# Count stage of a graph kernel: one-hots of eight segments per VectorE instruction, one register load per 24 segments, and segment tables laid over 125 partitions

## The chip, the cores and the metric

The kernel runs on one core of a Trainium2 chip. The metric is the device time of one execution in microseconds (us), as the median of several runs of the same program. Before the change that median is 5984.74 us.

## The reference, cut to what matters

There are 3125 nodes with 128 features each and 100,000 edges, sorted by destination. Four graph layers run in a row: an attention sum over edges, a transformer-like block, a message block and three mean-aggregating convolutions. Several of them only need to know how often each pair of nodes is joined:

```python
edge_index = jnp.stack([src, dst])
# layer 1: agg = segment_sum(msg[dst], src)
# layer 3, three times:
msg = x[src]
agg = jax.ops.segment_sum(msg, dst, num_segments=n)
deg = jax.ops.segment_sum(jnp.ones((src.shape[0],), x.dtype), dst, num_segments=n)
h_neigh = agg / jnp.maximum(deg, 1.0)[:, None]
```

Such a sum is the product of the features with a dense matrix of edge counts, 3125 by 3125. The kernel builds that matrix once, in both orientations, and the change is in how it is built.

## The kernel before, in words

Nodes are cut into `NB` = 25 blocks of 128. Edges lie in tiles of 128 (`J` = 832 tiles at most), one edge to a partition. The program is a row of stages. Each ends with a barrier over all engines, and inside one each engine runs an order of its own, written out by hand, with semaphores between them. The stages that matter here, in order:

1. `rank_stage` (L299) finds a place for each edge in two orders, by destination and by source.
2. `attention_stage` (L1056) works through the tiles in destination order. Beside it GpSimd (POOL) writes the edge ids in source order to DRAM with indirect DMAs, one for each of 782 columns. This is `IdScatter` (L279): the scatters need nothing of the stage they run in, so they are dealt out over three stages, columns 0 to 359 in the attention stage, 360 to 439 in the segment stage and 440 to 781 in the count stage (L1856, L1863, L1864). A stage can't end before its scatters have landed.
3. `segment_stage` (L654) makes tables. A segment is the part of one tile whose edges fall into one pair of blocks (destination block, source block); there are `NBK` = 625 pairs and at most `SEG` = 1408 segments. For each segment it needs the pair and the tile. It finds them by counting, for each segment number, how many pairs start at or before it: the starts lie as a grid of 25 by 25 on 25 partitions, and for each of three chunks of up to 512 segment numbers a loop over the 25 columns compares (VectorE, `past`, L784) and sums over the partitions on TensorE (L707 to L711). VectorE then derives tables from the sums (L787 to L797). After that the keys are transposed, and for each chunk they are spread to the segments by a product with one-hots of the tile number (L803, L729, L812).
4. `counts_stage` (L815) adds up the count matrix. VectorE makes for each segment a one-hot of source and one of destination, 128x128 bf16 each (L853, L854), in groups of `G` = 4 segments, with a ring of `Q` = 4 groups. Ahead of each group it copies the group's keys to a small tile (L844, L845). TensorE multiplies the two one-hots both ways (L881, L883), and adds into one of 16 places in PSUM whose address comes from a register. Its loop body covers 16 segments: it loads 16 addresses (L870) and 4 bounds (L871) into registers. As soon as the two blocks that share a PSUM bank are complete, ScalarE (ACT) copies the bank out and zeroes it (L895, L897), with a register load for every eight such banks, and SyncE (SP) stores the bank with three DMAs (L918, L922), over a ring of 4 output tiles. There are 313 banks to drain; below, "drain" means one of them.
5. `slots_stage` (L1262) reads the ids in source order back from DRAM.

Of the kernel before, what the change touches and what calls it, by code (L numbers as in the profile page):

```python
# [5 lines left out]
ALU = mybir.AluOpType  # L6
# [23 lines left out]
SEG = 1408  # L30
# [4 lines left out]
STEP = Q * G  # L35

J = -(-2 * ((E + NB * (2 * P - 1)) // (2 * P)) // STEP) * STEP
LOOPS = J // STEP
SEG_LOOPS = SEG // STEP
# [614 lines left out]
def segment_stage(k, o, ids):  # L654
# [6 lines left out]
    chunks = [(x, min(512, SEG - x)) for x in range(0, SEG, 512)]  # L661
    tiles = [(x, min(P, J - x)) for x in range(0, J, P)]
    R = slice(0, NB)
    with ExitStack() as c:
# [3 lines left out]
        change = k.sb("sg_change", [P, NB], BF16, c)  # L668
        past = k.sb("sg_past", [NB, 4, 512], BF16, c)
# [12 lines left out]
        with k.block() as block:  # L682
            @block.sync
            def _(sp):
                sp.wait_ge(laid, 3)
                sp.dma_start(k.seg_ends[0:1, :].rearrange("a (d s) -> a d s", d=NB), whole[R, 3, :]).then_inc(flat, 16)
                sp.wait_ge(flat, 16)
# [8 lines left out]
            def _(pe):  # L696
# [4 lines left out]
                for x, (at, w) in enumerate(chunks):  # L701
                    if x >= 2:
                        pe.wait_ge(taken, x - 1)
                    for s in range(NB):
                        n = x * NB + s
                        pe.wait_ge(pasts, n + 1)
                        pe.matmul(pc[:, x % 2, 0, 0:w], k.ones_h[R, :], past[:, n % 4, 0:w], start=(s == 0), stop=(s == NB - 1))  # L707
                        mm = pe.matmul(pc[:, x % 2, 1, 0:w], change[R, s:s + 1].to_broadcast([NB, P]), past[:, n % 4, 0:w],
                                       start=(s == 0), stop=(s == NB - 1))
                        if s == 0:  # L710
                            mm = pe.matmul(pc[:, x % 2, 2, 0:w], k.ones_h[R, :], past[:, n % 4, 0:w], start=True, stop=True)  # L711
                        mm.then_inc(summed, 1)
# [21 lines left out]
            def _(act):  # L734
# [4 lines left out]
                for x, (at, w) in enumerate(chunks):  # L739
                    act.wait_ge(expanded, x + 1)  # L740
                    act.copy(k.seg_lo[:, at:at + w], px[:, 1, 0:w]).then_inc(out_a, 1)

            @block.vector
            def _(dve):
# [24 lines left out]
                link(dve.tensor_tensor(change[R, 0:1], val[R, 0:1], px[R, 0, 1:2], ALU.subtract))  # L769
# [8 lines left out]

                for x, (at, w) in enumerate(chunks):
                    for s in range(NB):  # L780
                        n = x * NB + s
                        if n >= 4:
                            dve.wait_ge(summed, n - 3)
                        dve.tensor_scalar(past[:, n % 4, 0:w], iota_seg[R, at:at + w], start[R, s:s + 1], None, ALU.is_ge  # L784
                                          ).then_inc(pasts, 1)
                    dve.wait_ge(summed, (x + 1) * NB)
# [5 lines left out]
                    groups = slice(at // G, (at + w) // G)  # L792
# [3 lines left out]
                    dve.tensor_scalar(k.seg_at[0:1, at:at + w], slot_i[:, 1, 0:w], 2 * P, None, ALU.mult)  # L796
                    dve.tensor_scalar(k.seg_free[0:1, groups], slot_i[:, 0, 0:w].rearrange("a (n g) -> a n g", g=G)[:, :, G - 1], 2, 2,  # L797
                                      ALU.mult, ALU.add)
# [9 lines left out]
                for x, (at, w) in enumerate(chunks):  # L808
# [3 lines left out]
                    dve.tensor_tensor(k.seg_src[:, at:at + w], px[:, 0, 0:w], negsb[:, at:at + w], ALU.add).then_inc(out_v, 1)  # L812


def counts_stage(k, by_block, by_far, ids):  # L815
# [3 lines left out]
    onehots, staged, accumulated, freed, kept, cleared = (k.sem("ct_" + s) for s in (  # L819
        "onehots", "staged", "accumulated", "freed", "kept", "cleared"))  # L820
    stored = [k.sem(f"ct_stored{p}") for p in range(Q)]
    pairs = -(-NBK // 2)
    with ExitStack() as c:
        src_hot = k.sb("ct_src_hot", [P, Q, G, P], BF16, c)
        src_key = k.sb("ct_src_key", [P, Q, G], F32, c)
        dst_key = k.sb("ct_dst_key", [P, Q, G], F32, c)
        dst_hot = k.sb("ct_dst_hot", [P, Q, G, P], BF16, c)
        zeros = k.sb("ct_zeros", [P, 512], F32, c)
        out = k.sb("ct_out", [P, Q, 2, 2, P], F32, c)
        slots = k.ps("ct_slots", [P, 8 * 512], c)  # L830
        with k.block() as block:
# [5 lines left out]
            def _(dve):  # L837
# [3 lines left out]
                def keys_of(n, s):  # L841
                    if not isinstance(n, int) or n >= Q:
                        dve.wait_ge(onehots, n - Q + 1)
                    dve.tensor_copy(src_key[:, s, :], k.seg_src[:, ds(n * G, G)])  # L844
                    dve.tensor_copy(dst_key[:, s, :], k.seg_lo[:, ds(n * G, G)]).then_inc(staged, 1)  # L845
# [12 lines left out]
                keys_of(0, 0), keys_of(1, 1), keys_of(2, 2), keys_of(3, 3)  # L858
                body(0)
                with dve.Fori(1, SEG_LOOPS - 1) as i:  # L860
                    body(i)
                body(SEG_LOOPS - 1)
# [1152 lines left out]
```

## Time and profile before

| | us |
|---|---|
| median of 3 runs | 5984.74 (5984.13 to 5985.23) |
| the profiled execution | 5980.49 |
| its span, first to last instruction | 5978.7 |
| attention stage | 1122 to 1741 |
| segment stage | 1742 to 1876 |
| count stage | 1876 to 2574 |

Busy shares of the whole span are PE 68%, VectorE (DVE) 60%, ACT 26% and POOL 53%. They are means over some forty stages with different limits, so the stages that the change touches have to be read alone. Times in the rows are us from the start of the span. A label that ends in q, as PEldq, is the engine's sequencer, which handles registers, branches and waits. In a line of the timeline the first number is the start, the second the duration, and the brackets hold the idle time of that engine ahead of it with what ended it.

### The profile page before, as it was taken

The numbers are of one execution on the slowest core, as the hardware profiler recorded it, in microseconds if no ns is written. First come the engines' busy times: TensorE is split into PE (matmuls) and PEld (weight loads), VectorE is DVE, ScalarE is ACT, GpSimd is POOL, SyncE is SP. The second block draws the span as 40 slices with busy tenths as digits, with TensorE's granted clock in tenths as the row PEclk, the third lists the DMA queues.
The fourth block names the chain that finished last, engine by engine and source line by source line (L and its number), as shares of the span: only waits on it lengthen the run. The fifth ranks groups of instructions, "written<-read, shape, count | busy, mean of one in ns | idle before, by whom it ended". The sixth has DMA issues, their size and how long they took to land. (4 is left out here: it accounts for less than half of the span.)

```text
span 5978.7 us, 108483 instructions
## 1 busy us (share of the span) xinstructions
PE 4054.4 (68%) x27840; PEld 3339.3 (56%) x27841; DVE 3606.1 (60%) x11532; ACT 1572.5 (26%) x4579; POOL 3146.9 (53%) x3236
## 2 busy tenths in 40 slices
PE   4333333299987556538577777764899999949775
PEld 3222222299963444434466666664788888835333
DVE  7444444388886888866677777775544444450123
ACT  2000000299950356620111111111233333310000
POOL 1777777677426773000277777750677777710000
PEclk9955555599976555559788888876999999979888
DMA  7121111322200245517122222240223233336643
GB/s 226 53 54 54 52 54 52 67 54 52 52 26 15 78 120 146 159 41 264 54 77 76 77 77 77 77 61 11 73 77 77 76 77 77 76 43 246 241 177 141
DMA packets 597905, 536.15 MB, mean 90 GB/s; under 512 B 315474, under 2 KB 531278, under 8 KB 584990
## 3 DMA queue, kind: packets, MB, share of 16 engines
q1 hardware_dynamic: 481182, 370.32, 20.6%
q0 software_dynamic: 116608, 164.52, 10.8%
q8 instruction: 45, 0.74, 0.0%
q14 instruction: 70, 0.57, 0.0%
HBM read 389.07 MB, written 145.43 MB: 89 GB/s over the span
## 5 line engine op out<-in xcount | busy, mean ns | idle before, releaser
L1283 POOL DMA_INDIRECT es_rows<-table_kv,es_far x832 | 813.6, 978 | 876.2 <-ACT es_far L1277 648.0
L1283 POOL DMA_INDIRECT ms_rows<-table_a,ms_far x832 | 812.6, 977 | 457.4 <-ACT ms_far L1277 235.4
L275 POOL DMA_INDIRECT rows_by_dst<-rk_rows,at x782 | 757.5, 969 | 351.1 <-issue 237.8
L275 POOL DMA_INDIRECT ids_by_src<-src_meta,at x782 | 760.6, 973 | 279.2 <-issue 246.3
L440 PE MATMUL rk_po<-rk_rhs,rk_oht 128*128 128x200 f32 x400 | 203.1, 615 | 619.2 <-DVE rk_m L592 619.2
L881 PE MATMUL ct_slots<-ct_src_hot,ct_dst_hot 128*128 128x128 bf16 x1408 | 366.6, 285 | 283.3 <-issue 160.6
L440 PEld LDWEIGHTS rk_po<-rk_rhs,rk_oht 128*128 128x128 f32 x400 | 102.5, 317 | 642.0 <-DVE rk_m L592 524.0
L1040 PE MATMUL es_sums<-es_rows,es_woh 128*128 128x193 f32 x1664 | 425.3, 412 | 0.0
L1601 DVE TENSOR_SCALAR ms_oht<-ms_nodes,iota_col 128x512 bf16<-128x512 f32 x208 | 156.1, 751 | 380.1 <-PE ms_nodes L1047 378.3
L608 DVE TENSOR_TENSOR rk_weighed<-rk_rows,att_m 128x512 f32<-128x512 f32 x100 | 69.8, 698 | 520.1 <-DMA rk_rows<-in_edge_attr 520.1
L853 DVE TENSOR_SCALAR ct_src_hot<-iota_h,ct_src_key 128x128 bf16<-128x128 bf16 x1408 | 363.3, 263 | 32.2 <-PE ct_slots L883 22.1
L854 DVE TENSOR_SCALAR ct_dst_hot<-iota_h,ct_dst_key 128x128 bf16<-128x128 bf16 x1408 | 370.6, 267 | 0.0
L883 PE MATMUL ct_slots<-ct_dst_hot,ct_src_hot 128*128 128x128 bf16 x1408 | 366.5, 285 | 0.0
L1040 PEld LDWEIGHTS es_sums<-es_rows,es_woh 128*128 128x128 f32 x1664 | 364.1, 246 | 0.6 <-issue 0.6
L881 PEld LDWEIGHTS ct_slots<-ct_src_hot,ct_dst_hot 128*128 128x128 bf16 x1408 | 146.4, 104 | 368.5 <-issue 347.4
L1375 PE MATMUL es_lane<-ident,es_below 128*128 128x128 f32 x416 | 118.3, 373 | 305.9 <-DVE es_below L1458 305.8
L1562 PE MATMUL ms_phid<-ms_ft,w1c 128*128 128x128 f32 x1664 | 323.7, 276 | 0.0
L1563 PE MATMUL ms_phid<-ident,ms_rows 128*128 128x128 f32 x1664 | 323.5, 276 | 0.0
L1141 PE MATMUL at_score<-ident,at_rows 128*128 128x128 f32 x1664 | 301.7, 303 | 0.0
L953 PE MATMUL sg_gs_sums<-sg_gs_rows,A 128*128 128x512 f32 (+1 forms) x700 | 274.4, 555 | 32.5 <-DMA sg_gs_rows<-count_src 32.5
L1564 PE MATMUL ms_phid<-ms_oht,b_parts 128*128 128x256 bf16 x1248 | 243.5, 276 | 74.0 <-DMA ms_rows<-table_a,ms_far 70.8
L1113 ACT ACTIVATE at_square<-iota_row,at_rows 128x128 bf16<-128x128 f32 x832 | 265.1, 389 | 85.0 <-DMA at_rows<-rows_by_dst 83.2
(463 smaller groups left out, 10285.3 us busy)
## 6 DMA issues: line engine op xcount, KB each, us to landing
sg_gs_rows<-count_src SPq DMA_DIRECT2D x75, 1600.0 KB, 6.2
count_src<-ct_out SPq DMA_DIRECT2D x625, 64.0 KB
gs_rows<-count_dst SPq DMA_DIRECT2D x25, 1600.0 KB, 6.1
count_dst<-ct_out SPq DMA_DIRECT2D x312, 128.0 KB
rows_by_dst<-blank_row SPq DMA_DIRECT2D x1, 28288.0 KB
at_rows<-rows_by_dst SPq DMA_DIRECT2D x208, 136.0 KB
ms_feat<-rows_by_dst SPq DMA_DIRECT2D x208, 128.0 KB
rk_rows<-in_edge_attr SPq DMA_DIRECT2D x390, 64.0 KB
```

The costliest lines, as they stand in the source:

```text
L275: pool.indirect_dma_start(table, bass.IndirectOffsetOnAxis(ap=at[0:lanes, place:place + 1], axis=0), rows[0:lanes], None).then_inc(sent, 16)
L440: pe.matmul(both, oht[:, s, g, :], rhs[:, s % 2, g].rearrange("p t q s -> p (t q s)"), start=True, stop=False)
L853: dve.tensor_scalar(src_hot[:, s, g, :], k.iota_h[:], src_key[:, s, g:g + 1], None, ALU.is_equal)
L854: ins = dve.tensor_scalar(dst_hot[:, s, g, :], k.iota_h[:], dst_key[:, s, g:g + 1], None, ALU.is_equal)
L881: pe.matmul(slots[:, ds(at, P)], dst_hot[:, s, g, :], src_hot[:, s, g, :], start=False, stop=True, skip_group_check=True)
L883: pe.matmul(slots[:, ds(at + P, P)], src_hot[:, s, g, :], dst_hot[:, s, g, :], start=False, stop=True, skip_group_check=True).then_inc(acc ...
L953: mm = pe.matmul(sums[:, h:h + w], x[:, b, 0:D], rows[:, b % 3, h:h + w], start=(b == 0), stop=(b == NB - 1))
L1040: mm = pe.matmul(sums(g // 2), oh(g), rows(g), start=(g % 2 == 0), stop=(g % 2 == 1))
L1141: mm = pe.matmul(tile, rows[:, s, g, SCORE:SCORE + 1].to_broadcast([P, P]), k.ident[:], start=False, stop=True)
L1283: pool.indirect_dma_start(rows[:, s, g, 0:table.shape[1]], None, table, bass.IndirectOffsetOnAxis(ap=far[:, s, g:g + 1], axis=0)).then_inc ...
L1562: pe.matmul(tile, k.w1c[:, t, :], ft[:, s, q, :], start=False, stop=False)
L1563: pe.matmul(tile, rows[:, s, 2 * q + t, :], k.ident[:], start=False, stop=False)
```

## The change

- In the count stage a group is `GC` = 8 segments and the ring has `CQ` = 3 groups. One VectorE instruction makes all 16 one-hots of a group: an is_equal of a broadcast row of numbers (bf16) and a broadcast key (f32), 128 x 2048 outputs in bf16. The two keys of a segment lie side by side in a new table `seg_key`, and the copies of keys are gone.
- TensorE's loop body covers 24 segments instead of 16, and takes its 24 addresses and 3 bounds with one load of 27 registers from one table, `seg_words`.
- `SEG` is 1416, so 59 loop bodies instead of 88.
- In the segment stage the 625 starts are laid out as 125 partitions by 5. They are written to DRAM with the changes of tile, and read back, by three small DMAs; the loop over 25 columns becomes one of 5 columns and one more comparison over the old 25 partitions. Chunks have 480 segment numbers instead of 512.
- The scatters are dealt out anew: 475, 60 and 247 instead of 360, 80 and 342.

```diff
-SEG = 1408
+SEG = 1416
+GC = 8
+CQ = 3
+SEG_LOOPS = SEG // (CQ * GC)
+WORDS = CQ * GC + CQ
...
-def segment_stage(k, o, ids):
+def segment_stage(k, o, ids, flat_dram):
-    chunks = [(x, min(512, SEG - x)) for x in range(0, SEG, 512)]
+    chunks = [(x, min(SW, SEG - x)) for x in range(0, SEG, SW)]
+    F = 5
+    RF = slice(0, NBK // F)
...
-                sp.wait_ge(laid, 3)
+                sp.wait_ge(laid, 4)
+                sp.dma_start(flat_dram[0:1, :].rearrange("a (d s) -> (a d) s", d=NB), start[R]).then_inc(reloaded, 16)
+                sp.dma_start(flat_dram[1:2, :].rearrange("a (d s) -> (a d) s", d=NB), change[R]).then_inc(reloaded, 16)
+                sp.wait_ge(reloaded, 32)
+                sp.dma_start(spread_out[:], flat_dram.rearrange("t (p j) -> p t j", j=F)).then_inc(reloaded, 16)
...
-                    for s in range(NB):
-                        n = x * NB + s
+                    for j in range(F + 1):
+                        n = x * (F + 1) + j
                         pe.wait_ge(pasts, n + 1)
...
+                        if j < F:
+                            pe.matmul(pc[:, x % 2, 0, 0:w], k.ones_h[RF, :], past[:, n % 4, 0:w], start=(j == 0), stop=(j == F - 1))
+                            mm = pe.matmul(pc[:, x % 2, 1, 0:w], change_h[:, j:j + 1].to_broadcast([NBK // F, P]), past[:, n % 4, 0:w],
+                                           start=(j == 0), stop=(j == F - 1))
+                        else:
+                            mm = pe.matmul(pc[:, x % 2, 2, 0:w], k.ones_h[R, :], past[R, n % 4, 0:w], start=True, stop=True)
...
+                dve.wait_ge(reloaded, 48)
+                dve.tensor_copy(change_h[:], spread_out[:, 1, :]).then_inc(shaped, 1)
+                dve.wait_ge(shaped, 1)
...
 def counts_stage(k, by_block, by_far, ids):
...
                 def body(i):
-                    for p in range(Q):
-                        for n, s, _ in group(i, p, loops=SEG_LOOPS):
-                            reuse(dve, accumulated, n, Q, each=G)
-                            dve.wait_ge(staged, n + 1)
-                            for g in range(G):
-                                dve.tensor_scalar(src_hot[:, s, g, :], k.iota_h[:], src_key[:, s, g:g + 1], None, ALU.is_equal)
-                                ins = dve.tensor_scalar(dst_hot[:, s, g, :], k.iota_h[:], dst_key[:, s, g:g + 1], None, ALU.is_equal)
-                            ins.then_inc(onehots, 1)
-                            if not isinstance(n, int) or n + Q < Q * SEG_LOOPS:
-                                keys_of(n + Q, s)
+                    for p in range(CQ):
+                        for n, s, _ in group(i, p, loops=SEG_LOOPS, ring=CQ):
+                            reuse(dve, accumulated, n, CQ, each=GC)
+                            dve.tensor_tensor(hot[:, s].rearrange("p g t e -> p (g t) e"), over_blocks(k.iota_h[:], [P, 2 * GC, P]),
+                                              wide(k.seg_key[:, ds(n * GC, GC), :].rearrange("p g t -> p (g t)"), 2 * GC, [P, 2 * GC, P]),
+                                              ALU.is_equal).then_inc(onehots, 1)
...
-                    pe.load(registers, k.seg_at[0:1, ds(i * Q * G, Q * G)])
-                    pe.load(until, k.seg_free[0:1, ds(i * Q, Q)])
+                    pe.load(words, k.seg_words[0:1, ds(i * WORDS, WORDS)])
...
-                    for s in range(Q):
-                        pe.wait_ge(onehots, i * Q + s + 1)
+                    for s in range(CQ):
+                        pe.wait_ge(onehots, i * CQ + s + 1)
                         pe.wait_ge(freed, free[s])
-                        for g in range(G):
+                        for g in range(GC):
...
-        attention_stage(k, by_dst, sum0, even0, IdScatter(k, by_src, "ia", 0, 360))
+        attention_stage(k, by_dst, sum0, even0, IdScatter(k, by_src, "ia", 0, 475))
...
-        segment_stage(k, by_dst, IdScatter(k, by_src, "ic", 360, 440))
-        counts_stage(k, count_dst, count_src, IdScatter(k, by_src, "id", 440, FULL + 1))
+        segment_stage(k, by_dst, IdScatter(k, by_src, "ic", 475, 535), flat_dram)
+        counts_stage(k, count_dst, count_src, IdScatter(k, by_src, "id", 535, FULL + 1))
```

## Rows read from the trace of the kernel before

**Rows 1.** Windows by stage: us; busy us (instructions) by engine; PEclk; DMA share; GB/s.

```profile
1742.00:1876.00 134.00, 104.37 (x255) 40.69 (x255) 66.18 (x160) 4.25 (x10) 88.16 (x82) 0.64 0.02 1
1876.00:2574.00 698.00, 411.94 (x2816) 292.96 (x2816) 604.25 (x3521) 357.90 (x626) 328.89 (x342) 0.50 0.43 118
```

**Rows 2.** Waits in the count stage: us in total, times, longest.

```profile
PEld ct_slots L881 <- issue: 347.4, 352, 9.0
PE ct_slots L881 <- DVE ct_dst_hot L854: 75.0, 107, 8.4
```

**Rows 3.** Timeline of PEld over one loop body of the count stage.

```profile
1992.80 0.10 PEld L881 LDWEIGHTS ct_slots<-ct_src_hot,ct_dst_hot 128*128 128x128 bf16 x1 [2.60 <-issue]
1992.92 0.10 PEld L883 LDWEIGHTS ct_slots<-ct_dst_hot,ct_src_hot 128*128 128x128 bf16 x1
...
1994.02 0.10 PEld L881 LDWEIGHTS ct_slots<-ct_src_hot,ct_dst_hot 128*128 128x128 bf16 x1 [0.21 <-issue]
...
1998.18 0.10 PEld L883 LDWEIGHTS ct_slots<-ct_dst_hot,ct_src_hot 128*128 128x128 bf16 x1
2001.03 0.10 PEld L881 LDWEIGHTS ct_slots<-ct_src_hot,ct_dst_hot 128*128 128x128 bf16 x1 [2.75 <-issue]
```

**Rows 4.** Register loads by source line: ns min/median/max (16, 4 and 16 registers).

```profile
L870 PEldq TENSOR_LOAD <-seg_at x88: 1102/1268/1614, 1875.5 to 2561.6; - x88
L871 PEldq TENSOR_LOAD <-seg_free x88: 329/360/561, 1877.0 to 2563.2; - x88
L1022 PEldq TENSOR_LOAD <-src_block_i x27: 344/1597/1607, 2939.8 to 3999.2; - x27
```

**Rows 5.** Timeline of DVE: the same group, one loop body apart.

```profile
2406.30 0.26 DVE L853 TENSOR_SCALAR ct_src_hot<-iota_h,ct_src_key 128x128 bf16<-128x128 bf16 x1 [0.33 <-PE ct_slots L883]
...
2414.03 0.26 DVE L853 TENSOR_SCALAR ct_src_hot<-iota_h,ct_src_key 128x128 bf16<-128x128 bf16 x1 [0.33 <-PE ct_slots L883]
```

**Rows 6.** Groups by form: VectorE instructions with two inputs; busy us, mean ns.

```profile
L1289 DVE TENSOR_TENSOR ms_oh<-iota_row,dst_lo 128x512 f32<-128x512 f32 x208 | 142.7, 686 | 0.5 <-issue 0.5
L1713 DVE TENSOR_TENSOR B<-B,col 128x3200 f32<-128x3200 f32 x4 | 14.0, 3492 | 0.1
```

**Rows 7.** Windows over stretches of the count stage, columns as in Rows 1.

```profile
1888.00:2160.00 272.00, 160.34 (x1098) 114.01 (x1096) 239.25 (x1380) 94.15 (x161) 205.38 (x215) 0.50 0.30 78
2160.00:2318.00 158.00, 93.72 (x642) 66.63 (x641) 138.58 (x804) 91.54 (x160) 114.26 (x119) 0.50 0.50 134
2318.00:2571.00 253.00, 153.25 (x1048) 108.99 (x1048) 215.21 (x1289) 171.90 (x306) 0.00 (x0) 0.50 0.55 158
```

**Rows 8.** Timeline of SP's queue where it issues without a break.

```profile
2421.25 0.43 SPq L918 DMA_DIRECT2D count_dst<-ct_out  x1
...
2422.73 0.43 SPq L918 DMA_DIRECT2D count_dst<-ct_out  x1
```

**Rows 9.** Timelines of SP and DVE in the segment stage, start to end of its counting.

```profile
1749.47 0.87 SPq L686 DMA_DIRECT2D seg_ends<-sg_whole  x1
...
1752.12 1.80 DVE L784 TENSOR_SCALAR sg_past<-sg_iota,sg_grid 25x512 bf16<-25x512 f32 x4
...
1774.63 0.69 DVE L787 TENSOR_SCALAR sg_part<-sg_pc 128x512 f32<-128x512 f32 x1 [2.91 <-PE sg_pc L708]
...
1779.02 1.26 DVE L784 TENSOR_SCALAR sg_past<-sg_iota,sg_grid 25x512 bf16<-25x512 f32 x3
...
1826.80 5.62 DVE L803 TENSOR_SCALAR sg_hot<-sg_tile,sg_tcol 128x512 f32<-128x512 f32 x14
```

**Rows 10.** Timelines: POOL's last scatter, and DVE's last work, of the attention stage.

```profile
1581.54 0.96 POOL L275 DMA_INDIRECT ids_by_src<-src_meta,at  x1 [0.30 <-issue]
...
1740.27 0.18 DVE L1249 TENSOR_TENSOR at_own<-at_last_shift,at_own 128x25 f32<-128x25 f32 x1
```

**Rows 11.** POOL beside DVE: timeline of the segment stage; lines of the message stage.

```profile
1826.49 6.76 POOL L275 DMA_INDIRECT ids_by_src<-src_meta,at  x1 [0.30 <-issue]
...
L1283 POOL DMA_INDIRECT ms_rows<-table_a,ms_far x832 | 812.6, 977 | 457.4 <-ACT ms_far L1277 235.4 <-issue 222.0
```

More of the change, by code:

```diff
@@ L667, in segment_stage @@
         grid = k.sb("sg_grid", [P, 10, NB], F32, c)
-        change = k.sb("sg_change", [P, NB], BF16, c)
-        past = k.sb("sg_past", [NB, 4, 512], BF16, c)
+        change = k.sb("sg_change", [P, NB], F32, c)
+        spread_out = k.sb("sg_spread_out", [NBK // F, 2, F], F32, c)
+        change_h = k.sb("sg_change_h", [NBK // F, F], BF16, c)
+        past = k.sb("sg_past", [NBK // F, 4, 512], BF16, c)
         tile = k.sb("sg_tile", [P, SEG], F32, c)
@@ L777, in _ @@
                 dve.wait_ge(keyed, 3)
+                dve.wait_ge(reloaded, 48)
+                dve.tensor_copy(change_h[:], spread_out[:, 1, :]).then_inc(shaped, 1)
+                dve.wait_ge(shaped, 1)
                 for x, (at, w) in enumerate(chunks):
-                    for s in range(NB):
-                        n = x * NB + s
+                    for j in range(F + 1):
+                        n = x * (F + 1) + j
                         if n >= 4:
                             dve.wait_ge(summed, n - 3)
-                        dve.tensor_scalar(past[:, n % 4, 0:w], iota_seg[R, at:at + w], start[R, s:s + 1], None, ALU.is_ge
+                        rows, first = (RF, spread_out[:, 0, j:j + 1]) if j < F else (R, start[R, 0:1])
+                        dve.tensor_scalar(past[rows, n % 4, 0:w], iota_seg[rows, at:at + w], first, None, ALU.is_ge
                                           ).then_inc(pasts, 1)
-                    dve.wait_ge(summed, (x + 1) * NB)
+                    dve.wait_ge(summed, (x + 1) * (F + 1))
                     link(dve.tensor_scalar(part[:, 0:w], pc[:, x % 2, 2, 0:w], float(P * NB), float(-P * (NB - 1)), ALU.mult, ALU.add))
@@ L811, in _ @@
                         hots_of(x + 2)
-                    dve.tensor_tensor(k.seg_src[:, at:at + w], px[:, 0, 0:w], negsb[:, at:at + w], ALU.add).then_inc(out_v, 1)
+                    dve.tensor_tensor(k.seg_key[:, at:at + w, 0], px[:, 0, 0:w], negsb[:, at:at + w], ALU.add).then_inc(out_v, 1)
 def counts_stage(k, by_block, by_far, ids):
     nc = k.nc
-    onehots, staged, accumulated, freed, kept, cleared = (k.sem("ct_" + s) for s in (
-        "onehots", "staged", "accumulated", "freed", "kept", "cleared"))
+    onehots, accumulated, freed, kept, cleared = (k.sem("ct_" + s) for s in (
+        "onehots", "accumulated", "freed", "kept", "cleared"))
     stored = [k.sem(f"ct_stored{p}") for p in range(Q)]
@@ L823, in counts_stage @@
     with ExitStack() as c:
[L824 to L827, printed above, removed]
+        hot = k.sb("ct_hot", [P, CQ, GC, 2, P], BF16, c)
         zeros = k.sb("ct_zeros", [P, 512], F32, c)
@@ L830, in counts_stage, with one_hot @@
         slots = k.ps("ct_slots", [P, 8 * 512], c)
+        def one_hot(s, g, side):
+            return hot[:, s, g, side, :]
         with k.block() as block:
@@ L859, in _ @@
                 body(0)
-                with dve.Fori(1, SEG_LOOPS - 1) as i:
+                with dve.Fori(1, SEG_LOOPS) as i:
                     body(i)
-                body(SEG_LOOPS - 1)
             @block.tensor
             def _(pe):
-                registers = [pe.alloc_register(f"at{n}") for n in range(Q * G)]
-                until = [pe.alloc_register(f"until{n}") for n in range(Q)]
-                bounded = [pe.alloc_register(f"bounded{n}") for n in range(Q)]
+                words = [pe.alloc_register(f"word{n}") for n in range(WORDS)]
@@ L869, in _ @@
+                bounded = [pe.alloc_register(f"bounded{s}") for s in range(CQ)]
                 with pe.Fori(0, SEG_LOOPS) as i:
-                    pe.load(registers, k.seg_at[0:1, ds(i * Q * G, Q * G)])
-                    pe.load(until, k.seg_free[0:1, ds(i * Q, Q)])
-                    for reg, least in zip(until, bounded):
+                    pe.load(words, k.seg_words[0:1, ds(i * WORDS, WORDS)])
+                    for reg, least in zip(words[CQ * GC:], bounded):
                         pe.reg_alu(least, reg, 2, ALU.max)
-                    column = [pe.snap(reg, donate=True, min_val=0, max_val=15 * 2 * P) for reg in registers]
+                    column = [pe.snap(reg, donate=True, min_val=0, max_val=15 * 2 * P) for reg in words[0:CQ * GC]]
```

41 lines of the change are left out of this document (15 added, 26 removed).

## The prediction, made before the changed kernel was run

> **What bounds the kernel now.** The first view is the table of windows, one for each stage that the change touches [rows 1]. The segment stage lasts 134 us and no engine is full in it: VectorE is busy for 66 us, POOL for 88. The count stage lasts 698 us, VectorE is busy for 604 of them, TensorE for 412, at a granted clock of 0.50, its 1.2 GHz level. So VectorE looks like the bound. The waits of the same stage add something [rows 2]: the weight loads stood idle for 347 us with "issue" as the cause, which is time in TensorE's own sequencer, against 75 us in which the matmuls waited for a one-hot. The two engines are about equally late.
>
> The timeline of the weight loads shows it for one loop body of 16 segments, 32 matmuls [rows 3]. They start 0.12 us apart, from one group of 8 to the next it takes 1.22 us, and between the last of one body and the first of the next lie 2.85 us, in which the registers are loaded. The load of 16 takes 1.27 us and the load of 4 takes 0.36 [rows 4]. Without waits TensorE would need 28 steps of 0.122, 3 borders of 0.37 (1.22 - 7 x 0.122) and 2.85 us, 7.4 us in all. VectorE's turn for the same 16 segments is 2414.03 - 2406.30 = 7.73 us [rows 5]. 88 turns of 7.73 are 680 us, and the stage is that and its ends. VectorE is the bound by a third of a microsecond in each turn. Whatever frees VectorE alone gains 5%, and the next bound is TensorE's sequencer.
>
> Behind them stands the chain that drains the banks. Where SP has work waiting, it issues the three stores of one drain every 2422.73 - 2421.25 = 1.48 us [rows 8]. ACT needs less, 171.9 us for 153 drains, 1.12 us each, and a register load for every eight [rows 7].
>
> **The count stage after.** One instruction makes 2048 outputs. Two-input instructions of 512 and 3200 elements take 686 and 3492 ns [rows 6], so 1.044 ns for each element more, and 2048 take 686 + 1536 x 1.044 = 2290 ns. The nearest rows have f32 operands, and nothing shows bf16 beside f32; a faster form would be hidden, as now follows. Three of them with waits and the branch make about 7.2 us for 24 segments, 0.30 us a segment against 0.48 now. The copies of keys (0.2 us in each group) go with it.
>
> TensorE's body has 48 matmuls in 3 groups: 45 steps of 0.122 (5.5), 2 borders of 0.37 (0.7) and the gap. The gap is 2.85 us in [rows 3], and the two loads take 1.63 by their medians, so about 1.2 us is other work, branch and waits; with one load less I put 1.1. The new load takes 27 registers. From 4 to 16 registers is 0.91 us more, 0.076 each, so 1.27 + 11 x 0.076 = 2.1 us. That is the term that I trust least. Below stands 1.3 us, if a load's time hardly depended on its size. Above, 16 registers took 1.60 us at L1022 [rows 4], and 11 more at 0.126 us (1.6 us less a load of 8 at about 0.6, over 8 registers) make 3.0. I take 2.1, since the load of the same table by the same loop is the nearest row. Body: 5.5 + 0.7 + 1.1 + 2.1 = 9.4 us, 0.392 us a segment. TensorE is the bound, and VectorE has 2 us of air.
>
> That would be 59 x 9.4 = 555 us, if the drains kept up. The windows say where they don't [rows 7]; two matmuls are a segment, two ACT copies a drain. Until 2160 there are 549 + 14 (ahead of 1888) segments and 80 drains, 7 segments a drain: TensorE sets 563 x 0.392 = 221 us. To 2318, 321 segments and 80 drains: 126 us for TensorE, 118 for SP. From there 524 + 8 (the larger SEG) segments and 153 drains: 208.5 for TensorE, but 153 x 1.48 = 226 for SP. Sum 573. Ahead of the first matmul lie 6 us as now and 1 more for a larger first instruction, behind the last one 5. So 585 us instead of 698, **113 less**. 18 us of what TensorE could give go to SP's queue; what is late next is that queue, not VectorE.
>
> **The segment stage.** The counting runs from 1752.12 to 1826.80, 74.7 us [rows 9]. In its first chunk 51 matmuls of 512 columns take 22.5 us, 0.43 each and 0.7 around them, and VectorE's tables 4.4 us more until it can start on the next chunk. After: 11 matmuls of 480 columns, 11 x 0.40 + 0.7 + 0.1, and 4.2 for the tables, 9.5 us; three chunks 28.5. The new wait is for three DMAs, two of them one behind the other. SP's issue of such a small one takes 0.9 us [rows 9], and I put 2.2 us for each landing, so 0.9 + 0.5 + 2.2 + 0.6 + 2.2 = 6.4 us from 1749.6 to 1756.0, of which VectorE has other work until 1752.1: 4 us are added. Behind that wait stand all comparisons, and TensorE and ACT behind them; POOL doesn't wait for it. The landing has no row of its own here; between 1 and 4 us each, the term is 1.5 to 7.5. Sum: 74.7 - 28.5 - 4 = **42 less**. The store of `seg_ends` moves behind the three DMAs and is needed only by the next stage. What follows L803 keeps its work: three chunks with about as many columns in all, written at a stride of two.
>
> **The scatters.** They cost nothing where the stage outlasts them. Attention: POOL ends at 1581.5 + 1 [rows 10]; 115 more at 1.265 us (272 us for 215 of them [rows 7]) and 2 to land end at 1730, and VectorE works until 1740.5: 10 us of cover. Gone, each further scatter costs 1.3 us. Segments: 60 from 1745.4 take 76 us and a hold of 6 us (below), to about 1829, against a stage end that is now near 1833: 4 us of cover. Counts: 247 x 1.28 = 316 us of 585.
>
> **Sum.** The profiled execution took 5980.5 us; less 113 and 42 is 5825.5. The median of the runs is 4.2 us above that execution, so **5829.7**.
>
> **A rule against it.** POOL once took 6.76 us for a scatter that takes 0.96, while VectorE ran fourteen f32 one-input instructions (5.62 us) [rows 9, 11]. In the message stage two-input instructions as at L1289 run beside 832 gathers, whose mean is 977 ns, and in the count stage scatters kept 1.265 us beside one-hots [rows 7, 11]. The Trainium skill, "SBUF — State Buffer", section "Who interferes with whom", says that a VectorE instruction with two SBUF inputs contends with a GpSimd instruction that reads SBUF. By the 977 ns the gathers are not held, so by the trace the term is nothing; by the rule at its harshest it is the last rival.
>
> **Rivals.**
> - **The load is cheap** (1.3 us): 0.358 us a segment, 202 + 118 + 226 + 12 = 558 us, total 5803. For it: minima far below the medians in [rows 4]. Against: 4 and 16 registers scale almost in proportion.
> - **The load is dear** (3.0 us): 0.43 a segment, 242 + 138 + 229 + 12 = 621, total 5866. For it: the row of L1022.
> - **The drains bind harder**: SP's 1.48 us, ACT's register loads and the ring of 4 tiles don't overlap as they should, and a drain takes 1.6 us in the last two stretches. 233 x 0.12, and 8 us where TensorE was the bound: total about 5850.
> - **Full clock**: longer unbroken runs of matmuls (16 instead of 8) get 2.4 GHz and a step of 0.062 us. Then VectorE binds at 0.31 us: 175 + 118 + 226 + 12 = 531, total 5776. Against it: 128 columns at 1.2 GHz are 0.107 us, less than the step of 0.122, so the sequencer sets the step now and would go on to.
> - **Slower: POOL is held.** VectorE's 2.29 us instructions hold each scatter, so that only one goes in the 2 us gap of each body. 59 scatters go beside the bodies and 188 are left, 188 x 1.265 = 238 us behind the last segment: the stage takes 823 us, total 6068. With two in a gap it is 748 us and 5993. So it decides from fewer than about two a body. Against it stand the 977 ns and the 1.265 us.
>
> **How the numbers follow.** Runs of this kernel can tell 0.2%, 12 us, from no change. Forecast 0.60, cheap load 0.08, dear load 0.12, harder drains 0.12, full clock 0.03, POOL held 0.05, of which 0.02 lies within 0.2%. All others are faster by over 100 us: faster 0.95, same 0.02, slower 0.03. The range takes in the cheap and the dear load, dear load with some of the harder drains, and 8 us either way for the segment stage: 5790 to 5885.
>
> **What would show it.** A median load of 27 registers of 2.1 us and 9.4 us between loads in the first half of the stage; the VectorE instruction at 2.29 us and VectorE waiting for TensorE; stores 1.48 us apart through the last third, with TensorE waiting for ACT's zeroed banks; a count stage of 585 us and a segment stage of 92; the last scatter of attention at 1729 and the attention stage unchanged. It is wrong if POOL's scatters lengthen, if a load is far from 2.1 us, or if VectorE's instruction is over 3 us, from where it binds.

## The result, and the profile after

The changed kernel takes 6045.64 us (median of 4 runs, 6038.89 to 6053.08), the kernel before 5984.98 beside it (4 runs, 5984.13 to 5987.25): a ratio of 1.0101, 95% interval 1.0084 to 1.0119. It is 1% slower; 5829.7 us was forecast, 2.6% faster. The profiled execution took 6038.9 us, its span is 6037.1.

Windows by stage, columns as in [rows 1]; the stretches are all before the segment stage, the segment stage, the count stage, and all behind it:

```profile
0.00:1742.00 1742.00, 976.72 (x8206) 863.47 (x8207) 1059.56 (x3392) 621.47 (x2326) 1208.95 (x1265) 0.69 0.26 68
1742.00:1835.00 93.00, 55.69 (x135) 22.67 (x135) 37.33 (x100) 4.25 (x10) 67.34 (x61) 0.76 0.02 1
1835.00:2630.00 795.00, 382.36 (x2832) 291.74 (x2832) 399.89 (x179) 353.87 (x626) 360.00 (x247) 0.60 0.36 104
2630.00:6037.00 3407.00, 2586.94 (x16563) 2163.43 (x16563) 1880.52 (x4464) 588.54 (x1617) 1625.04 (x1664) 0.86 0.35 98
```

To a tenth, from the stages' first instructions: the segment stage went from 131.2 us (1744.0 to 1875.2) to 93.2, the count stage from 698.5 (to 2573.7) to 795.1. -38.0 and +96.6, with -2.3 ahead of them and +2.1 behind, are the 58.4 us between the spans. In the count stage the busiest engine, VectorE, is busy for half of the time; it has fallen from 604 to 400 us, as meant. The waits there, columns as in [rows 2]:

```profile
PEld ct_slots L887 <- issue: 448.7, 177, 17.7
ACT ct_out L900 <- PE ct_slots L888: 397.4, 99, 20.4
DVE ct_hot L864 <- PE ct_slots L888: 377.9, 58, 8.6
PE ct_slots L887 <- issue: 358.3, 47, 8.8
PE ct_slots L887 <- DVE ct_hot L864: 40.0, 8, 17.0
PE ct_slots L887 <- ACT ct_slots L902: 14.8, 5, 3.7
```

ACT and VectorE wait for TensorE, and TensorE almost only for "issue", 358 us against 55 for VectorE and ACT. VectorE's 58 waits are one for each turn but the first. What sits in that issue time is the register load. The row of its line, with columns as in [rows 4], over the stage and then for three turns one behind the other:

```profile
L876 PEldq TENSOR_LOAD <-seg_words x59: 2398/7029/8073, 1835.0 to 2611.4; - x59
...
L876 PEldq TENSOR_LOAD <-seg_words x1: 2987/2987/2987, 2097.9 to 2097.9; - x1
...
L876 PEldq TENSOR_LOAD <-seg_words x1: 7402/7402/7402, 2108.2 to 2108.2; - x1
...
L876 PEldq TENSOR_LOAD <-seg_words x1: 7064/7064/7064, 2122.8 to 2122.8; - x1
```

7.03 us by the median, not 2.1. The minimum is what teaches: the same instruction, of the same 27 registers, took about 3 us in one turn and over 7 in the next three, and so on through the stage. Turns 0, 4, 8 to 56, 15 of them, have 2.40 to 3.07 us, the other 44 have 6.37 to 8.07. A turn's words start at 27 x 4 = 108 bytes times its number, which is a multiple of 16 bytes for every fourth. The turns follow: 9.65 to 10.3 us where the load is cheap, 13.6 to 15.3 where it is dear, the first and the last turn left out.

POOL and VectorE over the same stretch, timelines (start, duration):

```profile
2041.09 3.00 POOL L278 DMA_INDIRECT ids_by_src<-src_meta,at  x1 [1.69 <-issue]
2044.39 1.91 POOL L278 DMA_INDIRECT ids_by_src<-src_meta,at  x1 [0.30 <-issue]
2046.61 1.89 POOL L278 DMA_INDIRECT ids_by_src<-src_meta,at  x1 [0.30 <-issue]
2048.81 0.95 POOL L278 DMA_INDIRECT ids_by_src<-src_meta,at  x1 [0.30 <-issue]
```
```profile
2040.97 6.71 DVE L864 TENSOR_TENSOR ct_hot<-iota_h,seg_key 128x2048 bf16<-128x2048 bf16 x3 [7.45 <-PE ct_slots L888]
```

Beside the three VectorE instructions (to 2047.7) the scatters take 3.00, 1.91 and 1.89 us, in the gap behind them 0.95. So it is through the whole stage: 101 of its scatters take over 1.2 us, and each of these ends 0.83 us after a VectorE instruction has ended. The last one of the stage started at 2272, long before the end.

### The profile page after: what moved, and what is told of

Read it like the earlier page. It is cut to its first block and busy times, and to the rows that moved or that the text cites. A ratio compares the mean times of both kernels' runs of the same rounds, so it can differ in the third digit from the quotient of the medians.

```text
span 6037.1 us, 103108 instructions
## 1 busy us (share of the span) xinstructions
PE 4001.7 (66%) x27736; PEld 3341.3 (55%) x27737; DVE 3377.3 (56%) x8133; ACT 1568.1 (26%) x4579; POOL 3261.3 (54%) x3236
## 5 line engine op out<-in xcount | busy, mean ns | idle before, releaser
L278 POOL DMA_INDIRECT ids_by_src<-src_meta,at x782 | 881.3, 1127 | 267.9 <-issue 246.5
L887 PE MATMUL ct_slots<-ct_hot 128*128 128x128 bf16 x1416 | 355.7, 276 | 418.9 <-issue 358.3
L864 DVE TENSOR_TENSOR ct_hot<-iota_h,seg_key 128x2048 bf16<-128x2048 bf16 x177 | 396.1, 2289 | 377.9 <-PE ct_slots L888 377.9
L887 PEld LDWEIGHTS ct_slots<-ct_hot 128*128 128x128 bf16 x1416 | 146.0, 103 | 474.5 <-issue 448.7
L888 PE MATMUL ct_slots<-ct_hot 128*128 128x128 bf16 x1416 | 354.9, 275 | 0.0
L900 ACT COPY ct_out<-ct_slots 128x512 f32<-128x512 f32 x313 | 182.0, 581 | 420.0 <-PE ct_slots L888 397.4
```

Of the source, the lines that this page charges most:

```text
L278: pool.indirect_dma_start(table, bass.IndirectOffsetOnAxis(ap=at[0:lanes, place:place + 1], axis=0), rows[0:lanes], None).then_inc(sent, 16)
L864: dve.tensor_tensor(hot[:, s].rearrange("p g t e -> p (g t) e"), over_blocks(k.iota_h[:], [P, 2 * GC, P]), wide(k.seg_key[:, ds(n * GC, GC ...
L887: pe.matmul(slots[:, ds(at, P)], dst_hot, src_hot, start=False, stop=True, skip_group_check=True)
L888: pe.matmul(slots[:, ds(at + P, P)], src_hot, dst_hot, start=False, stop=True, skip_group_check=True).then_inc(accumulated, 1)
```

## The experiments

**Three theories.** A (theory 1 in the expectations): TensorE's register load reads 16 bytes, four words, at a time where its words are contiguous and start on a boundary of 16 bytes, and otherwise word by word, so that the layout with 27 words a turn is the fault. B (theory 2): a load of more than some number of registers, or of a count that is no multiple of four, is dear, wherever it starts. C (theory 3): the load is held by what runs beside it, VectorE's wide instruction or the transfers. In the cuts of code below `...` stands for lines left out; a minus marks the line of the changed kernel or of e1, in e2 and e6 that of the kernel before. Ratios are to the kernel before, on the same chip; its medians there were 5987.7 (e1 to e4), 5991.0 (e5 to e8), 5982.1 (e9 to e11) and 5985.8 us (e12).

**e1: 28 words a turn.**

```diff
-WORDS = CQ * GC + CQ
+WORDS = CQ * GC + CQ + 1
...
+                    dve.tensor_scalar(turns[:, :, CQ * GC + CQ:WORDS],
+                                      slot_i[:, 0, 0:w].rearrange("a (l s) -> a l s", s=CQ * GC)[:, :, 0:1], 0, None, ALU.mult)
```

> The changed kernel with one edit: a turn's words in seg_words are 28 instead of 27 (a 28th word that nothing uses), so every load starts at a multiple of four words. In the changed kernel 15 of 59 loads of 27 registers took 2.4 to 3.1 us and 44 took 6.4 to 8.1 us, every fourth one being a fast one. Theory 1 (a load reads four words at a time where it starts on a multiple of four, and word by word elsewhere): all 59 loads take about 2.0 to 2.4 us (7 reads), the loop body about 9.5 us, the count stage about 590 us instead of 795, the total about 5840 us. Theory 2 (a load of more than 16 or so registers is slow for its size, and the fast ones are chance): most loads stay at 6.4 us or more and the total near 6050 us. Theory 3 (VectorE's 2.29 us instructions hold TensorE's loads): loads stay slow, 5 us or more beside them.

Measured: 5847.29 us (5834.26 to 5852.19), ratio 0.9757 (0.9741 to 0.9773). The load's row, and SP's queue late in the stage:

```profile
L878 PEldq TENSOR_LOAD <-seg_words x59: 1885/2282/2632, 1838.2 to 2413.4; - x59
```
```profile
2349.74 0.43 SPq L925 DMA_DIRECT2D count_dst<-ct_out  x1
2350.21 0.96 SPq L929 DMA_DIRECT2D count_src<-ct_out  x2
2351.22 0.43 SPq L925 DMA_DIRECT2D count_dst<-ct_out  x1
2351.70 0.96 SPq L929 DMA_DIRECT2D count_src<-ct_out  x2
```

One word more for each turn, and one register more to load, take 207 us off the count stage: 588.4 us (1838.0 to 2426.4), where 585 were forecast for the change. Turns are 9.1 to 9.9 us from the second on, until late. SP's queue issues without a break, 1.48 us a drain.

**e2 and e6: the kernel before, with its table one word, and two words, later.** The lines are those of e2.

```diff
-                    pe.load(registers, k.seg_at[0:1, ds(i * Q * G, Q * G)])
+                    pe.load(registers, k.seg_at[0:1, ds(i * Q * G + 1, Q * G)])
...
-                    dve.tensor_scalar(k.seg_at[0:1, at:at + w], slot_i[:, 1, 0:w], 2 * P, None, ALU.mult)
+                    dve.tensor_scalar(k.seg_at[0:1, at + 1:at + w + 1], slot_i[:, 1, 0:w], 2 * P, None, ALU.mult)
```

> The kernel before with one edit: the table seg_at is shifted by one word, so each load of 16 registers starts one word off a multiple of four. Theory 1: 16 reads instead of 4, at 0.24 to 0.28 us each, so the load takes about 4.1 us instead of 1.27, TensorE's body 7.3 + 2.8 = 10.1 us instead of 7.73 and the count stage about 890 us instead of 698; total about 6180 us. Theory 2 (size) and theory 3 (two-input instructions of VectorE): nothing changes, load 1.27 us, total 5980 us.

> The kernel before, with the table seg_at laid two words (8 bytes) later, so that no load of 16 registers starts on a boundary of 16 bytes, but each on one of 8. Theory of 16-byte reads (a read brings four words only if they start on a boundary of 16 bytes, otherwise the words come one by one): the load costs what it cost one word off, 3.8 to 4.9 us (e2), and the count stage lasts 900 to 930 us. Rival, reads may start on any boundary of 8 bytes: 1.3 us, stage 700 us. Rival, five reads with the first and last partial: 1.5 to 1.7 us, stage 703 to 710 us.

Measured: 6201.4 and 6204.1 us (one run each), count stages of 916.6 and 915.7 us. Row of the load with one word's shift, and with two:

```profile
L870 PEldq TENSOR_LOAD <-seg_at x88: 3813/4462/4915, 1877.4 to 2779.6; - x88
```
```profile
L870 PEldq TENSOR_LOAD <-seg_at x88: 3819/4456/4902, 1877.9 to 2779.4; - x88
```

16 registers, the engines, the instructions and the transfers of before, and the load costs 3.5 times as much as in [rows 4]. B and C have no part in that. A boundary of 8 bytes brings nothing. The loads and the stage came out somewhat dearer than the 4.1 us and 890 us that e2 expected.

**e7: 27 registers from turns of 28 words.**

```diff
-                    pe.load(words, k.seg_words[0:1, ds(i * WORDS, WORDS)])
+                    pe.load(words[0:WORDS - 1], k.seg_words[0:1, ds(i * WORDS, WORDS - 1)])
```

> The kernel of e1, in which PE loads 27 registers from each turn's 28 words, as the change does, and leaves the 28th where it is: only the place of the words differs from the changed kernel. If the place alone made its loads dear, all 59 loads cost what every fourth of them costs there, 2.4 to 3.1 us (nine reads, six of four words and three of one), 0.1 to 0.6 us more than the 28 of e1, and the count stage lasts 588 to 615 us. Rival, 27 registers are dear because the count is no multiple of four: 6 to 8 us a load, as in most turns of the changed kernel, and a stage of some 800 us or more.

Measured: 5861.31 us, ratio 0.9776 (0.9759 to 0.9792); all 59 loads 2.34 to 3.26 us, median 2.81; count stage 608.0 us. The count of 27 isn't the fault, the place is. Loading the unused 28th word is cheaper than leaving it: 2.28 us for seven reads of four, 2.81 for six of four and three of one.

The loads, side by side (medians; reads counted by theory A):

| load | reads | us | us a read |
|---|---|---|---|
| 4 words, on the boundary [rows 4] | 1 | 0.36 | 0.36 |
| 16 words, on the boundary [rows 4] | 4 | 1.27 | 0.32 |
| 28 words, on it (e1) | 7 | 2.28 | 0.33 |
| 32 words, on it (e9, below) | 8 | 2.57 | 0.32 |
| 27 words, on it (after, every fourth; e7) | 9 | 2.70; 2.81 | 0.30; 0.31 |
| 18 words, on it [rows 4, L1022] | 6 | 1.60 | 0.27 |
| 16 words, off it (e2) | 16 | 4.46 | 0.28 |
| 27 words, off it (after) | 27 | 7.31 | 0.27 |
| 8 words, every second one, by ACT (before, L903, below) | 8 | 2.24 | 0.28 |

That words must lie side by side is argued from the last row alone, and that one is ACT's.

**e3: the new segment stage alone**, with the count stage of before.

```diff
-                    turns = k.seg_words[:].rearrange("a (l r) -> a l r", r=WORDS)[:, at // (CQ * GC):(at + w) // (CQ * GC), :]
...
+                    dve.tensor_scalar(k.seg_at[0:1, at:at + w], slot_i[:, 1, 0:w], 2 * P, None, ALU.mult)
...
-        attention_stage(k, by_dst, sum0, even0, IdScatter(k, by_src, "ia", 0, 475))
+        attention_stage(k, by_dst, sum0, even0, IdScatter(k, by_src, "ia", 0, 380))
```

> Only the part of the change in the segment stage (starts over 125 partitions, three small DMAs, chunks of 480), with the count stage of before; the scatters are dealt 380, 60 and 342, so that POOL stays covered. By the two traces the segment stage went from 134 to about 94 us in the changed kernel, so I expect 40 us less than the kernel before, 5944 us; if the gain were only that of moved scatters, nothing.

Measured: 5960.05 us, ratio 0.9955 (0.9938 to 0.9972), 28 us less where 40 were expected. The segment stage fell by 37.3 us to 93.9, the count stage, whose instructions are those of before, rose from 698.5 to 703.1, and what lies behind it by 1.3.

**e4: e1 with 115 scatters moved into the count stage**, 362 there instead of 247.

```diff
-        attention_stage(k, by_dst, sum0, even0, IdScatter(k, by_src, "ia", 0, 475))
+        attention_stage(k, by_dst, sum0, even0, IdScatter(k, by_src, "ia", 0, 360))
...
-        segment_stage(k, by_dst, IdScatter(k, by_src, "ic", 475, 535), flat_dram)
-        counts_stage(k, count_dst, count_src, IdScatter(k, by_src, "id", 535, FULL + 1))
+        segment_stage(k, by_dst, IdScatter(k, by_src, "ic", 360, 420), flat_dram)
+        counts_stage(k, count_dst, count_src, IdScatter(k, by_src, "id", 420, FULL + 1))
```

> As e1_words28, but the scatters are dealt 360, 60 and 362 instead of 475, 60 and 247: 115 more in the count stage. In the changed kernel a scatter of the count stage took 1.80 us from one to the next instead of 1.28. If VectorE's 2.29 us instructions hold POOL, the pitch is 1.8 us or more (they stand closer together here), 362 scatters take 650 us or more and set the end of the stage, total 5900 us or more. If they don't, 362 x 1.28 = 463 us lie beside the 590 us of the stage and the total is that of e1_words28.

Measured: 5912.98 us (one run). TensorE was done at 2419, the last scatter started at 2493.6, and the stage ended at 2498.8, 665.8 us long. A scatter came every 1.83 us instead of 1.28. POOL is held, and it sets the end of this kernel's count stage; in e1 it had some 110 us to spare, in the changed kernel 350.

**e5: e1 with the two stores into `count_src` made one.**

```diff
+                    if m == 2 and b // NB == (b + 1) // NB:
+                        sp.dma_start(far[:, b % NB:b % NB + 2, b // NB, :], out[:, s, :, 1, :]).then_inc(stored[s], 16)
+                        continue
...
```

The lines left out count the landings to match.

> The kernel of e1 (28 words a turn), with the two 64 KB stores of a drain into count_src made one transfer of 128 KB wherever both blocks have the same d (300 of 313 drains): two issues on SP in place of three. If SP's pitch of 1.48 us a drain sets the last third of the count stage (the reading of e1), then the drains follow the next of their holders: the copies of ScalarE, or the body of 9.1 to 9.9 us with some 7 drains in it, 1.3 to 1.4 us a drain; over the last 150 drains that is 150 x 0.1 to 0.18 = 15 to 27 us less than e1, a count stage of 561 to 573 us where e1 has 588. Rival: what holds the drains there is the writing itself (bytes, not issues): then the count stage stays within 5 us of 588.

Measured: 5852.54 us, ratio 0.9764 (0.9748 to 0.9781); count stage 597.9 us, 10 longer. Its waits from 2250 to 2420 us:

```profile
PE ct_slots L891 <- ACT ct_slots L906: 44.4, 14, 3.7
ACT ct_out L904 <- PE ct_slots L892: 23.9, 11, 2.3
PE ct_slots L891 <- DVE ct_hot L868: 12.6, 7, 3.3
```

The stage was 10 us longer where 15 to 27 less were expected, and the rival's 5 us are passed too. SP now stood idle between drains, and still they came every 1.46 us over the last 100. What holds them is ACT itself. Its timeline over one change of eight, and the row of its register load there:

```profile
2328.50 0.59 ACT L906 COPY ct_slots<-ct_zeros 128x512 f32<-128x512 f32 x1
...
2329.69 0.59 ACT L906 COPY ct_slots<-ct_zeros 128x512 f32<-128x512 f32 x1
2332.52 0.58 ACT L904 COPY ct_out<-ct_slots 128x512 f32<-128x512 f32 x1 [2.25 <-PE ct_slots L892]
...
2333.72 0.58 ACT L904 COPY ct_out<-ct_slots 128x512 f32<-128x512 f32 x1
...
L912 ACTq TENSOR_LOAD <-seg_ends x1: 2555/2555/2555, 2329.7 to 2329.7; - x1
```

Inside a group of eight a drain follows the last by 1.19 us. Between two groups ACT loads eight registers, 2.56 us from 2329.7, and its next copy starts 0.27 us behind the load. The view puts that gap down to TensorE, since the matmul's semaphore was the last one asked for, but the load fills it. Over the last 120 drains, the very last one left out, no other gap is longer than 0.1 us and the copy always follows the load by 0.27 us, so ACT never waits for TensorE there, and TensorE waits for ACT. Seven steps of 1.19 and one of 3.3 to 3.5 us are 1.46 to 1.48 us a drain. SP was a bound in e1, with ACT 0.02 us behind it. The 10 us come from earlier in the stage: by drain 193 e5 is 11 us behind e8. TensorE's register loads grew from 2.27 to 2.61 us beside the larger transfers.

**e8 and e11: e1 twice more**, beside the kernels to be compared with it.

> The kernel of e1 again, on the same chip as the three beside it, so that they can be set against it: 5835 to 5860 us, ratio 0.974 to 0.978 to the kernel before, count stage 585 to 592 us.

> The kernel of e1 once more, on the same chip as the two beside it: count stage 585 to 592 us, ratio 0.974 to 0.978 to the kernel before.

Measured: 5844.49 and 5833.30 us, ratios 0.9752 (0.9736 to 0.9768) and 0.9752 (0.9736 to 0.9769); count stages of 588.2 us both.

**e9 and e10: a wait for a free bank ahead of every four segments**, in e1 and in e5.

```diff
-WORDS = CQ * GC + CQ + 1
+WORDS = CQ * GC + 2 * CQ + 2
...
-                        pe.wait_ge(freed, free[s])
                         for g in range(GC):
+                            if g % G == 0:
+                                pe.wait_ge(freed, free[2 * s + g // G])
```

> The kernel of e1, in which PE waits for a free bank ahead of every four segments, as the kernel before did, not of every eight: six words instead of three per turn for it, and a turn of 32 words (24 places, 6 waits, 2 unused), all 32 loaded, eight reads of four words, 2.2 to 2.7 us. In e5 PE waited 44 us of the last 170 for a copy of ScalarE that frees a bank, with SP idle between its issues: if a group of eight waits because it asks for the bank of its last segment ahead of its first matrix multiply, then these waits shrink by half, and the last third runs at what comes next, SP's 1.48 us a drain, so that the count stage stays near e1's 588: 580 to 592 us. Rival: the waits are of the load's own length (PE late by the load, ScalarE late by PE), the granularity changes nothing, and the stage is 590 to 600 us from 0.2 us more of load.

> The kernel of e9 with the merged stores of e5. If SP's issues and the coarse wait each held the last third at 1.46 to 1.48 us a drain, only both together free it: a drain every 1.35 to 1.42 us over the last 100, a count stage of 565 to 583 us, faster than e1 and e9 by 5 to 20 us. Rival: the drains are held by the loop of load, matrix multiplies and copies, whatever is waited for: 1.46 us a drain, and 590 to 600 us as in e5.

Measured: 5853.24 and 5859.78 us, ratios 0.9788 (0.9772 to 0.9804) and 0.9795 (0.9779 to 0.9811); count stages of 602.4 and 616.3 us; loads of 2.57 and 2.97 us. Both expectations missed: the drains keep 1.46 to 1.48 us in the last 100, TensorE still waits for a free bank (36.6 us of 170 in e9, against 31.7 and 24.6 in e1 and e11), and each tenth of a us of load goes into all 59 turns. Both stages are also longer than the 590 to 600 us of the rivals. These had the drains held by the loop of load, matmuls and copies; it isn't the size of the step in which TensorE waits, but the loop that holds them is ACT's alone, 1.19 us and its own load as in e5, in all but a few steps. A shorter load of ACT was not run.

**e12: e1 with 12 scatters fewer in the segment stage.** The forecast had put POOL's last landing of that stage at about 1829 us and the end at 1833. In the changed kernel the last scatter started at 1826.54 and VectorE ended at 1825.7, but the next stage began at 1834.9. What stood between is a row of the line that ends a stage:

```profile
L77 POOLq DRAIN  x1: 4959/4959/4959, 1828.9 to 1828.9; - x1
```

```diff
-        segment_stage(k, by_dst, IdScatter(k, by_src, "ic", 475, 535), flat_dram)
-        counts_stage(k, count_dst, count_src, IdScatter(k, by_src, "id", 535, FULL + 1))
+        segment_stage(k, by_dst, IdScatter(k, by_src, "ic", 475, 523), flat_dram)
+        counts_stage(k, count_dst, count_src, IdScatter(k, by_src, "id", 523, FULL + 1))
```

> The kernel of e1, with 48 scatters in the segment stage instead of 60, and the other 12 in the count stage, where POOL ends 110 us ahead of the stage. In the changed kernel the last scatter of the segment stage started at 1826.54 us, VectorE's last work ended at 1825.7, and the next stage began only at 1834.9. If it is POOL that holds the end (the last landing and what POOL does behind it at the end of a stage), then the segment stage ends 12 x 1.27 us earlier on POOL and with VectorE's last work: 85 to 87 us in place of 92 to 93, and the count stage stays at 588: 5 to 8 us less than e1 in all. Rival: the gap is the stage's own change-over, whatever POOL has left: 92 to 93 us as in e1, and no gain.

Measured: 5838.86 us, ratio 0.9753 (0.9736 to 0.9769). The segment stage lasts 84.2 us (1746.8 to 1831.0), 7.7 less than e1's 91.9, the count stage 589.5. The next stage now begins 1.1 us behind VectorE's last work, as before the change. The DRAIN took less, too:

```profile
L77 POOLq DRAIN  x1: 3979/3979/3979, 1818.4 to 1818.4; - x1
```

Twelve scatters fewer make it 0.98 us shorter, 0.082 us each. The trace before had such a row in the same stage, behind 80 scatters and under the cover of VectorE:

```profile
L74 POOLq DRAIN  x1: 6592/6592/6592, 1857.4 to 1857.4; - x1
```

In the whole time it can't be told from e1, whose three medians span 14 us.

## Why the prediction was wrong

**The step that failed** is the term "The new load takes 27 registers ... 2.1 us", with its upper bound of 3.0. Its working took the cost to go by the number of registers. It goes by the number of reads, and that depends on where the words start (e1, e2, e6, e7); 27 words a turn put three turns in four off the boundary. 44 loads at 7.3 instead of 2.1 and 15 at 2.7 are 44 x 5.2 + 15 x 0.6 = 238 us more. Less the 18 us that the drains no longer took, that is 220, against the 210 us by which the stage exceeds its 585. e1 shows it from the other side: with that one term put where the forecast had it (2.28 us), the stage lasts 588.4 us, and the kernel 0.9757 of before, forecast 0.9741.

Two signs stood in the trace. L1022 in [rows 4], which I used for the upper bound, was misread: by the code its load takes 18 registers (nine groups, two words each), not 16 as the heading of the rows says. Its words lie side by side and start at a multiple of four words, so they are four reads of four words and two of one, 1.60 us or 0.27 each: the price of six reads, not of a dearer register. And ACT's load of 8 words at a stride of two, in the same stage, took more than the 16 registers of TensorE's (before, register load of line 903):

```profile
L903 ACTq TENSOR_LOAD <-seg_ends x39: 1904/2241/2597, 1875.8 to 2554.9; - x39
```

Half the registers at 1.8 times the price; the prediction didn't use that row. The Trainium skill, "Runtime: NRT & Kernel Launch", section "Instruction fetch mechanics", gives about 200 ns a register, "even for bulk", for loads that the runtime adds. By it 27 registers would be an estimated 5.4 us, outside my bounds; the rows here lie on both sides, 0.08 us a register on the boundary and 0.27 off it, and the rows decide.

**What held and what didn't, point by point.**
- The wide VectorE instruction: 2290 ns worked out, 2289 measured. VectorE waits for TensorE.
- TensorE's turn without its load: forecast 7.3 us (9.4 - 2.1). Measured, median turn less median load: 7.2 to 7.4 (after, both kinds; e1; e7; e9). So the rival "Full clock" didn't come: the stage's granted clock read 0.60, and a turn's matmuls took what they took before.
- The last third: the forecast had SP at 1.48 us a drain, and "ACT needs less", 1.12 us and a register load that was given no price. e1 shows the pitch. With its load ACT needs 1.46 to 1.48 us (e5), so the step on ACT failed, and luck hid it, because SP's term has the same size. (In the rival "The drains bind harder" the 8 us are to be taken off: 28 - 8 = 20 us.)
- The segment stage: 42 less forecast, 38.0 measured. Counting, 74.7 us before, lasts from 1751.91 to 1779.20, 27.3 (forecast 28.5); the three DMAs made its start 2.1 us later in the stage, not 4. Those two are 45 us. What was missed is POOL: its "4 us of cover" was counted to the last landing and against an end at 1833, but VectorE ended at 1825.7, and POOL's last scatter with the DRAIN of 4.96 us behind it held the stage for 8 us more (e12).
- The scatters of the attention stage: the last was forecast for 1729, and started at 1723.58 against VectorE's end in that stage at 1738.2. Covered.

**The rule and the mean.** The step "A rule against it" read the mean of 977 ns at L1283 as gathers that aren't held. The row of single durations in that stage, before, says otherwise:

```profile
L1283 POOL DMA_INDIRECT ms_rows<-table_a,ms_far x832: 940/944/1472, 4200.7 to 5272.1; - x167
```

A median of 944 with a mean of 977 and a longest of 1472 is a minority that is held by up to 0.53 us: 75 of the 832 gathers take over 1.0 us, every one beside the instruction of L1289, which lasts only 0.68. Beside 2.29 us instructions the same thing is plain: a scatter every 1.8 to 1.9 us (after 1.78, e4 1.83, e1 1.94). The Trainium skill, "SBUF — State Buffer", section "SBUF: two separate sides", says that such a VectorE instruction and a GpSimd instruction that reads SBUF lock each other out for a whole instruction. The traces agree for POOL, whose held scatters end 0.83 us behind a VectorE instruction's end. For VectorE they don't show it: all 177 of its wide instructions took 2.27 to 2.29 us. The prediction's rival "POOL is held" had the mechanism and too high a price, since one scatter gets through with each VectorE instruction. e4 is where it decides: at 362 scatters and 1.83 us each.

**What stays open.** e3's profiled execution is 31 us shorter than the one before the change, as its stages add up (37.3 less, 4.6 and 1.3 more); why its count stage took 4.6 us more isn't shown. e1 lies between 5833 and 5847 us with the same two stages: what lies behind the count stage took 3424 us in e1's profile, 3413 in e8's, 3407 in e11's and 3405 before, without an edit in it. Nor do the runs say why a read off the boundary is slower late in the stage (6.4 to 8.0 us a load), though e5's larger transfers raised loads too.

## What to carry to other kernels

Before packing values for one register load, work out where each turn's words start, not only how many there are: pad the stride to a multiple of 16 bytes and load the padding too. Price every engine's register loads: ACT's, of 8 words at a stride of two, is 0.3 us of each drain. Laid side by side on a boundary the 8 words would be two reads, an estimated 0.6 us by the table, in place of 2.2 to 2.6; no run tried it. When a view names what ended a gap, look whether a register load fills it. Read minimum, median and maximum of an instruction before its mean, and let a spread of a factor of three, or of 50% in a few, ask which ones and beside what. When an engine's work is moved under cover, the cover must reach past what that engine does at the stage's end, its last landing and its DRAIN included.

## What the runs showed of the hardware

- Register loads of TensorE from SBUF: 0.32 us for each four words on a boundary of 16 bytes, 0.27 to 0.28 for each single word off it, with one word's or two words' shift alike. Beside other traffic a load is dearer (28 words: 2.27 us in e8, 2.61 in e5).
- Indirect DMAs of POOL are held by a two-input VectorE instruction, though its larger input and its output are bf16 and they write no SBUF tile: 1.9 us beside 2.29 us instructions, 0.96 otherwise. Not by such instructions alone: in [rows 11] one was held for 5.8 us beside one-input instructions, and the first of the changed count stage took 7.34 us, though it started 4.2 us ahead of the first wide instruction, beside VectorE's memsets.
- POOL's DRAIN behind a stage of scatters: 0.06 us and 0.0817 us for each scatter, where the count starts anew after every 112. That is a fit to the rows, within 0.01 us in all of them: 6.59 us behind 80 scatters, 4.96 behind 60, 3.98 behind 48, but 2.26 behind 475 (27 over 448), 2.91 behind 259 (35 over 224), 1.93 behind 247 (23 over 224), 0.55 behind 342 (6 over 336), 9.05 behind 782 (110 over 672). The two stages of 832 gathers don't follow it (18 us), and no run shows the mechanism.
- The granted clock of the first 1743 us was 0.70 in e1 and 0.99 in e8, the same kernel, and the stretch took the same time: TensorE's rows, windows of e1 and then of e8:

```profile
0.00:1743.00 1743.00, 977.76 (x8206) 864.10 (x8207) 1058.95 (x3387) 621.40 (x2326) 1215.57 (x1264) 0.70 0.25 68
```
```profile
0.00:1743.00 1743.00, 974.82 (x8206) 861.28 (x8207) 1055.78 (x3384) 621.16 (x2325) 1220.20 (x1264) 0.99 0.25 68
```

The count stage began at 1838.0 in the one and 1840.3 in the other.
